# Spreading the gates of a mixture of experts: two chunks by DMA, two by early products, and the experts' second layer gated out of PSUM

## The chip, the cores and the metric

The kernel is written for one core of a Trainium2 chip. The metric is the device time of one execution in microseconds. Engines are named as in the profile: PE (TensorE), DVE (VectorE), ACT (ScalarE), POOL (GpSimd), SP (SyncE).

## The reference

A small audio tower for 64 sequences, cut into 45 tokens of 64 features each (8 sequences and 2 halves share a chunk). Everything is float32. Layer norms stand between the stages.

```python
h = _L0_tok_ref(x, ...)                       # patches @ W, layer norm
h = h + _L0_attn_ref(_layernorm(h), ...)      # softmax attention, batch norm, relu
h = h + _L0_ffn_ref(_layernorm(h), ...)       # top-1 of 32 experts, 16 hidden
h = h + _L1_attn_ref(_layernorm(h), ...)      # phases by tanh, cos/sin scores, causal
h = h + _L1_ffn_ref(_layernorm(h), ...)
```

The change is in the last one:

```python
h = relu(x @ eW1[e] + eb1[e])        # 4 experts, 64 -> 128
h = relu(h @ eW2[e] + eb2[e])        # 128 -> 64
o = h @ eW3[e] + eb3[e]              # 64 -> 64
shared = relu(relu(x @ sW1 + sb1) @ sW2 + sb2) @ sW3 + sb3
topv, topi = top_k(softmax(x @ gW + gb), 2)
out = shared + sum(softmax(topv)[k] * o[topi[k]] for k in range(2))
```

## The kernel before, in words

The tokens lie in 4 chunks `c` of 360 columns (8 sequences of 45 tokens). The 128 partitions are two halves `h` of 64 features; each half holds its own sequences. PSUM has 8 banks. A list by hand, `held`, says which tile takes which bank after which, so a product waits (`claim`) until the tile before it in its bank is drained. Each engine runs a list of calls in an order written out by hand. An instruction waits on semaphores for its inputs (`arrived`: the bank is filled; `evacuated`: it is drained).

The last stage works so. `gate_logits(c)` gives the gate scores of a chunk, and VectorE turns those of a group `g` of two chunks, in some 25 small operations from `gate_bias` to `gates_lo`, into four weights per token (zero for the experts not chosen). `gate_rows(c)` turns them by products with the identity into rows of PSUM, `gates_out` copies these to `gT`. The float32r format of `gT` holds fewer bits, so a weight is kept as a high and a low row. `gate_spread(c, i)` multiplies `gT` by a 0/1 matrix `gsel` and so spreads the weights of half `i // 2` and of the experts of pair `i % 2` over 128 partitions, one expert per 64.

`expert_first(c, x)`, `expert_out` and `expert_second(c, i)` give the two layers; `second_out(c, i)` on ScalarE adds the bias `eb2`, clips at zero and writes `e2`. `gated(c, i)` on VectorE multiplies the spread gates in PSUM by `e2` and writes `ge`. `shared_third(c)` opens the bank of `fin` with the gated bias of the third layer (`b3s` by `gT`) and the shared branch, `expert_third(c, i)` adds the third layer on `ge`, `finish(c)` adds the rest and SP stores the chunk.

Other names in the steps: `keys_out` (GpSimd) writes the keys of the first attention, which `scores(c)` needs; `add_h01` (GpSimd) adds two inputs of the residual; `router_bias` opens the bank of the router's logits; `centre_early` and `centre_late` are the two halves of a layer norm's centring, the second of which waits for `relu` or `clip_y` after the batch norm. `phase_tanh` and the sines on ScalarE come before `scores_pair`.

Of the kernel before, what the change touches and what calls it, by code (L numbers as in the profile page):

```python
# [19 lines left out]
TT = 60  # L20
# [30 lines left out]
    ("eW3", 2 * D), ("eB3", P), ("gsel", HALVES * 2 * P),  # L51
# [14 lines left out]
def psum_plan():  # L66

    held = [  # L70
        ["setup", ("tok", 0), "fold1", ("var1", 1), ("var1", 3), ("pv", 0), ("cen2", 0), ("var2", 2), ("oh", 0), ("hid",
        0, 6), ("hid", 1, 3), ("hid", 2, 4), ("oh", 3), ("hid", 3, 4), ("k1", 0), ("k2", 0), ("hid", 3, 3), ("ret", 1),
# [12 lines left out]
        ("lg", 3), ("hid", 1, 5), ("hid", 0, 7), ("hid", 2, 6), ("hid", 3, 1), ("v3", 1), ("hid", 3, 2), ("st", 0),  # L85
# [6 lines left out]
        [("tok", 3), ("cen1", 3), ("q", 3), ("v", 1), ("pv+", 1), ("cen2", 2), ("hid", 0, 5), ("hid", 1, 0), ("hid", 1,  # L92
# [11 lines left out]
    ]  # L104
    plan = {}
    for b, tiles in enumerate(held):
        released = 0
        for use, tile in enumerate(tiles):
            plan[tile] = (b, use, released, tiles[use - 1] if use else None)
            released += not tile[0].endswith("+")  # L110
    return plan


def audio_tower_kernel(nc, xblk, wpack, out):
    plan = psum_plan()
    each = range(CHUNKS)
    with ExitStack() as ctx:
# [53 lines left out]
        b3s = sb("b3s", P, dt=F32R)  # L171
        router_bs = sb("router_bs", HALVES * NE, dt=F32R)
# [3 lines left out]
        e2 = sb("e2", 2, 4, CW)  # L176
# [9 lines left out]
        gp = sb("gp", CHUNKS, NT, P, dt=F32R)  # L186

        hl, x3, xk = q, x2, e2[:, 0]
# [742 lines left out]
        def _(act):  # L931
# [133 lines left out]
            def second_out(c, i):  # L1065
                t = ("e2", c, i)
                arrived(act, t)
                if c >= 2:
                    evacuated(act, ("g", c - 2, i))
# [990 lines left out]
```

## Time and profile before

| | |
|---|---|
| time, median of 3 runs | 138.85 us (138.07 to 140.56) |
| the profiled execution | 138.76 us, span 137.0 us |
| PE busy | 131.7 us, 96% |
| DVE busy | 93.1 us, 68% |
| ACT busy | 84.6 us, 62% |
| POOL busy | 30.5 us, 22% |
| moved by DMA | 5.55 MB |

The span is that of the engines' work; the time is what the device reports for the whole execution. A float32 product appears as two records per matmul, a float32r one as one. Busy is the union of an engine's records, and the ends of matmuls are modelled, so for PE the distance from one start to the next says more than the duration.

### The profile page before, as it was taken

To read this page: it belongs to the slowest core of one execution; us is meant where nothing else is said; L and a number is where in the kernel's file an instruction comes from. 1 tells how busy PE (TensorE), PEld (TensorE's weight loads), DVE (VectorE), ACT (ScalarE), POOL (GpSimd) and SP (SyncE) were. 2 spreads that over 40 slices of the span, in tenths; PEclk is the share of its full clock that TensorE was granted. 3 is DMA by queue.
4 is the path that set the end of the run, shared out by engine and by line. 5 is a ranking of instruction groups with operands and counts; after the bars stand their busy time and mean duration, and the time that the engine had idled before them with its cause. 6 is when DMAs were issued, how large, how long until landed. Compare 5 with 4: busy or idle time off the path is not lost.

```text
span 137.0 us, 3825 instructions
## 1 busy us (share of the span) xinstructions
PE 131.7 (96%) x1510; PEld 81.1 (59%) x1510; DVE 93.1 (68%) x236; ACT 84.6 (62%) x174; POOL 30.5 (22%) x45
## 2 busy tenths in 40 slices
PE   6899999999999999999999999999999999999991
PEld 6844665897545867445465733657665677445650
DVE  0004779999656959765758444799966789957853
ACT  3038896645479763425898428999978996352400
POOL 5000049899902300870000001300000310000000
PEclk9999999999999999999999999999999999999999
DMA  4998000000000000000000000000000000000303
GB/s 90 411 467 366 0 5 0 5 0 0 7 2 0 5 0 0 0 5 0 0 5 0 5 0 0 7 0 5 5 2 0 5 0 0 5 0 0 110 0 108
DMA packets 1602, 5.55 MB, mean 40 GB/s; under 512 B 177, under 2 KB 817, under 8 KB 1457
## 3 DMA queue, kind: packets, MB, share of 16 engines
q1 hardware_dynamic: 1440, 4.93, 9.3%
q10 hardware_dynamic: 144, 0.38, 0.8%
q8 instruction: 12, 0.20, 0.6%
q14 instruction: 6, 0.04, 0.1%
HBM read 4.57 MB, written 0.74 MB: 39 GB/s over the span
## 4 chain that ended last, share of the span: by engine, by line
PE 86%; DVE 8%; ACT 2%; issue 1%; DVEq 0%
PE psum L520 8%; PE psum L373 8%; PE psum L666 8%; PE psum L652 5%; PE psum L500 5%; PE psum L330 4%; PE psum L692 3%; PE psum L532 3%; PE psum L704 3%; PE psum L510 2%; PE psum L674 2%; DVE e L1430 2%; PE psum L685 2%; PE psum L348 2%; PE psum L548 2%; PE psum L503 2%
## 5 line engine op out<-in xcount | busy, mean ns | idle before, releaser
L1297 POOL TENSOR_TENSOR xl<-x,xh 128x360 fp32r<-128x360 f32 x4 | 3.5, 887 | 45.9 <-DVE xh L1495 45.6
L373 PE MATMUL psum<-sq,W 128*128 128x360 f32 x32 | 12.7, 490 | 0.3 <-ACT sq L939 0.3
L945 ACT ACTIVATE rstd<-psum,eps 128x360 f32<-128x360 f32 x20 | 11.2, 558 | 2.8 <-PE psum L373 1.6
L666 PE MATMUL psum<-hid,W 128*64 128x360 f32 x64 | 12.6, 475 | 0.0
L520 PE MATMUL psum<-hid,W 128*64 128x360 f32 x64 | 12.3, 485 | 0.0
L1518 DVE TENSOR_SCALAR hid<-psum 128x360 f32<-128x360 f32 x17 | 8.5, 526 | 4.9 <-PE psum L510 4.9
L939 ACT ACTIVATE sq<-psum 128x360 f32<-128x360 f32 x16 | 7.4, 464 | 6.5 <-PE psum L348 4.8
L1070 ACT ACTIVATE e<-psum,W 128x360 f32<-128x360 f32 x16 | 8.4, 559 | 4.5 <-PE psum L666 4.3
L1013 ACT ACTIVATE hid<-psum 128x360 f32<-128x360 f32 x15 | 6.5, 471 | 7.1 <-PE psum L510 7.1
L1700 DVE TENSOR_SCALAR hid<-psum,W 128x360 f32<-128x360 f32 x19 | 10.3, 583 | 0.6 <-PE psum L655 0.6
L1388 DVE TENSOR_TENSOR x<-psum,rstd 128x360 f32<-128x360 f32 x16 | 8.3, 529 | 3.5 <-ACT rstd L949 3.3
L949 ACT ACTIVATE rstd<-rstd 128x360 f32<-128x360 f32 x20 | 9.9, 503 | 0.4
L1708 DVE TENSOR_TENSOR ge<-psum,e 128x360 f32<-128x360 f32 x16 | 7.7, 526 | 2.4 <-PE psum L674 2.3
L652 PE MATMUL psum<-xh,e1s 64*128 64x360 f32 x64 | 8.7, 349 | 0.0
L500 PE MATMUL psum<-xh,w1s 64*128 64x360 f32 x64 | 8.6, 345 | 0.0
L1284 POOL TENSOR_SCALAR e<-x 128x360 f32<-128x360 f32 x4 | 4.5, 1113 | 16.9 <-DVE x L1388 16.6
L373 PEld LDWEIGHTS psum<-sq,W 128*128 128x128 f32 x32 | 5.3, 188 | 4.4 <-issue 1.9
L666 PEld LDWEIGHTS psum<-hid,W 128*64 128x64 f32 x64 | 4.6, 136 | 4.6 <-issue 3.0
L1291 POOL TENSOR_TENSOR xl<-x,xh 128x360 fp32r<-128x360 f32 x4 | 3.7, 935 | 14.7 <-ACT xh L1000 7.6
L1378 DVE SCALAR_TENSOR_TENSOR z<-psum,tokW_centred,rstd 128x360 f32<-128x360 f32 x4 | 2.4, 592 | 6.7 <-ACT rstd L949 6.6
L1063 ACT ACTIVATE hid<-psum,W 128x360 f32<-128x360 f32 x13 | 6.7, 565 | 0.3 <-PE psum L655 0.2
L500 PEld LDWEIGHTS psum<-xh,w1s 64*128 64x128 f32 x64 | 5.3, 184 | 2.4 <-issue 1.6
(206 smaller groups left out, 305.0 us busy)
## 6 DMA issues: line engine op xcount, KB each, us to landing
W<-wpack SPq DMA_DIRECT2D x1, 2410.0 KB, 11.0
X<-xblk SPq DMA_DIRECT2D x3, 368.0 KB, 5.6
out<-X SPq DMA_DIRECT2D x4, 180.0 KB, 1.9
W<-wpack SPq DMA_DIRECT2D x1, 451.0 KB, 5.1
X<-xblk ACTq DMA_DIRECT2D x1, 368.0 KB, 4.0
W<-wpack SPq DMA_DIRECT2D x1, 129.5 KB, 3.7
```

The source lines that it names most:

```text
L373: mm(ps(t), w("mean"), sq[:, c, :], start=True, stop=True).then_inc(full(t), 1)
L500: mm(ps(pair[h]), w1s[half[h], i, m, :], xh[half[h], c, :], start=(i == 0), stop=False)
L520: last = mm(ps(t, half[h]), w("W2", m * D, D), hid[:, c % 2, h * MT + m, :], start=False, stop=(m == MT - 1))
L652: mm(ps(pair[h]), e1s[half[h], i, x * P:(x + 1) * P], x4h[half[h], c, :], start=(i == 0), stop=False)
L666: last = mm(ps(t, half[j]), w("eW2", x * D, D), hid[:, c % 2, h * EX + x, :], start=True, stop=True)
L945: f(rstd[:, c, :], ps(t), ACT.Ln, bias=eps[:, 0:1]).then_inc(free(t), 1)
L949: f(rstd[:, c, :], rstd[:, c, :], ACT.Exp, scale=-0.5).then_inc(rstd_ready[i], 1)
L1070: f(e2[:, c % 2, i, :], ps(t), ACT.Relu, bias=w("eb2", i % 2, 1)).then_inc(free(t), 1)
L1388: tt(by_batch(dst[:, c, 0:CW]) if i > 1 else xa[:, c, :, 0:TOK], by_batch(ps(t)), by_batch(rstd[:, c, :]), ALU.mult).then_inc(free(t), 1)
L1518: ts(hid[:, c % 2, i, :], ps(t), 0.0, None, ALU.max).then_inc(free(t), 1)
L1700: ts(hid[:, c % 2, h * EX + x, :], ps(t), w("eb1", x, 1), 0.0, ALU.add, ALU.max).then_inc(free(t), 1)
L1708: tt(ge[:, c % 2, i, :], ps(t), e2[:, c % 2, i, :], ALU.mult).then_inc(free(t), 1)
```

## The change

The weights of the gates of chunks 0 and 1 (`SENT = 2`) are no longer spread by products. After `gate_rows(c)` eight rows of PSUM, now holding each weight in full, are copied to the partitions 32 to 39 of `q` (`gate_rows_out`). SP then sends each row by a DMA to 64 partitions of a new buffer `gsp`: sixteen DMAs, two for each `(c, i)`. For chunks 2 and 3 `gate_spread` stays, and `spread_out` copies its product to `gsp`.

`gated` now reads the second layer out of PSUM. Since relu(a + b) g = max(a, -b) g + b g, it computes max(a, -eb2) times the spread gate in one instruction, and the term b g goes into the third layer's bias: `third_bias` computes `eb2` by `eW3` once, `third_bias_out` adds it to `eB3`, GpSimd splits the sum into high and low. `second_out` on ScalarE and its buffer `e2` are gone.

```diff
-        e2 = sb("e2", 2, 4, CW)
+        gsp = sb("gsp", 2, 4, CW)
+        SENT = 2
+        gp2 = sb("gp2", SENT, NT, P, dt=F32R)
@@ SP
+            def spread_gates(c, i):
+                sp.wait_ge(rows_ready[c], 1)
...
+                for j in range(2):
+                    row = 32 + 2 * i + j
+                    sp.dma_start(gsp[half[j], c % 2, i, :],
+                                 q[row:row + 1, c, 0:CW].rearrange("p (o n) -> p o n", o=1).broadcast_to([1, D, CW]))\
+                        .then_inc(spread[c][i], 16)
+            spread_gates(0, 0)
+            spread_gates(0, 2)
+            spread_gates(0, 1)
+            spread_gates(0, 3)
+            spread_gates(1, 0)
+            spread_gates(1, 2)
+            spread_gates(1, 1)
+            spread_gates(1, 3)
+            store(0)
@@ PE, gate_rows
-                    last = mm(bank[plan[t][0]][:, 2 * u * TT:2 * (u + 1) * TT], gp[:, c, u, :],
-                              ident_r[:, :].rearrange("p (s t) -> p s t", s=2)[:, :, 0:TT], start=True, stop=True)
+                    last = mm(at, gp[:, c, u, :], columns, start=True, stop=(c >= SENT))
+                    if c < SENT:
+                        last = mm(at, gp2[:, c, u, :], columns, start=False, stop=True)
+            def third_bias():
+                pe.wait_ge(w_loaded[2], 16)
+                claim(pe, "b3p")
+                b = bank[plan["b3p"][0]]
+                for h in range(HALVES):
+                    for pair in range(2):
+                        for r in (0, D):
+                            last = mm(b[r:r + 2 * HALVES * EX, D * (1 - h):D * (2 - h)],
+                                      w("eb2s", (pair * 2 + h) * 2 * HALVES * EX, 2 * HALVES * EX),
+                                      w("eW3", pair * D, D), start=(pair == 0), stop=(pair == 1))
+                last.then_inc(full("b3p"), 1)
@@ ACT
+            def gate_rows_out(c):
+                t = ("gt", c)
+                arrived(act, t)
+                f(q[32:40, c, 0:CW], ps(t, slice(32, 40)), ACT.Copy).then_inc(rows_ready[c], 1)
-            def second_out(c, i):
+            def spread_out(c, i):
...
-                f(e2[:, c % 2, i, :], ps(t), ACT.Relu, bias=w("eb2", i % 2, 1)).then_inc(free(t), 1)
+                f(gsp[:, c % 2, i, :], ps(t), ACT.Copy).then_inc(free(t), 1)
@@ POOL
+                for t in (gp, gp2):
+                    pool.memset(t[:, :, :, :].bitcast(F32), 0.0).then_inc(gp_clear, 1)
@@ DVE
+            def third_bias_out():
+                arrived(dve, "b3p")
+                b = bank[plan["b3p"][0]]
+                ts(least2[:, :], w("eb2"), -1.0, None, ALU.mult)
+                for r in (0, D):
+                    rows = slice(r, r + 2 * HALVES * EX)
+                    last = tt(b3f[rows, :], b[rows, 0:P], w("eB3", rows=rows), ALU.add)
             def gated(c, i):
-                t = ("g", c, i)
+                t = ("e2", c, i)
                 arrived(dve, t)
-                evacuated(dve, ("e2", c, i))
+                if c < SENT:
+                    dve.wait_ge(spread[c][i], 32)
+                else:
+                    evacuated(dve, ("g", c, i))
...
-                tt(ge[:, c % 2, i, :], ps(t), e2[:, c % 2, i, :], ALU.mult).then_inc(free(t), 1)
+                stt(out=ge[:, c % 2, i, :], in0=ps(t), scalar=least2[:, i % 2:i % 2 + 1], in1=gsp[:, c % 2, i, :],
+                    op0=ALU.max, op1=ALU.mult).then_inc(free(t), 1)
@@ the orders of PE, ACT, DVE and POOL and the list of banks are written anew, for example on PE
-            centre_early(0)
-            router_bias(0)
+            router_bias(3)
             bn_average()
+            third_bias()
```

On GpSimd, just after the fill of constants, `keys_out` (TENSOR_SCALAR, of `x`) and `add_h01` (`h<-h,x`) stood ahead of the casts of the router's bias, the identity and the first weights:

```order
L1284 TENSOR_SCALAR e<-x 128x360 x2
L1278 TENSOR_TENSOR h<-h,x 128x360
L1284 TENSOR_SCALAR e<-x 128x360
L1278 TENSOR_TENSOR h<-h,x 128x360
L1284 TENSOR_SCALAR e<-x 128x360
L1264 CAST router_bs<-W 64x64
L1271 TENSOR_TENSOR router_bs<-W,router_bs 32x64
L1264 CAST ident_b<-W 128x128
L1264 CAST w1s<-W 128x512
```

Now:

```order
L1332 TENSOR_SCALAR gsp<-x 128x360
L1312 CAST router_bs<-W 64x64
L1319 TENSOR_TENSOR router_bs<-W,router_bs 32x64
L1312 CAST ident_b<-W 128x128
L1312 CAST w1s<-W 128x512
L1332 TENSOR_SCALAR gsp<-x 128x360 x3
```

The second to fourth `keys_out` moved behind four operations on weights, and `add_h01` farther back.

On TensorE around the batch norm (`bn,W` is its average, `h,W` `centre_early`, `q,W` `centre_late`, `router_bs,ones` `router_bias`) before:

```order
L455 MATMUL psum<-h,W 128x360
L466 MATMUL psum<-router_bs,ones 128x192
L450 MATMUL psum<-bn,W 128x2
L455 MATMUL psum<-h,W 128x360
L466 MATMUL psum<-router_bs,ones 128x192
L455 MATMUL psum<-h,W 128x360 x2
L459 MATMUL psum<-q,W 128x360 x2
```

Now:

```order
L480 MATMUL psum<-h,W 128x360
L491 MATMUL psum<-router_bs,ones 128x192
L475 MATMUL psum<-bn,W 128x2
L679 MATMUL psum<-W 16x64 x8
L480 MATMUL psum<-h,W 128x360 x3
L484 MATMUL psum<-q,W 128x360 x2
L491 MATMUL psum<-router_bs,ones 128x192
L398 MATMUL psum<-sq,W 128x360 x2
```

`third_bias` (`psum<-W 16x64`) came in, and one `router_bias` moved behind the second `centre_late`.

On TensorE at the end of the kernel, from the second group's `gate_rows` (`ident_r,gp`) on; `route,gsel` is `gate_spread`, `route,b3s` and `h,W` are `shared_third`, `hid,W` is `expert_second`, `ge,W` is `expert_third`. Before, up to the last run of `expert_third`:

```order
L639 MATMUL psum<-ident_r,gp 128x120 x6
L674 MATMUL psum<-route,gsel 128x360
L666 MATMUL psum<-hid,W 64x360 x2
L692 MATMUL psum<-ge,W 64x360 x2
L666 MATMUL psum<-hid,W 64x360 x4
L692 MATMUL psum<-ge,W 64x360
L666 MATMUL psum<-hid,W 64x360 x2
L674 MATMUL psum<-route,gsel 128x360 x8
L682 MATMUL psum<-route,b3s 128x360
L685 MATMUL psum<-h,W 64x360 x2
L682 MATMUL psum<-route,b3s 128x360
L685 MATMUL psum<-h,W 64x360 x2
```

Now, up to the last five `expert_third`:

```order
L666 MATMUL psum<-ident_r,gp 128x120 x6
L707 MATMUL psum<-hid,W 64x360 x2
L715 MATMUL psum<-route,gsel 128x360 x3
L723 MATMUL psum<-route,b3s 128x360
L726 MATMUL psum<-h,W 64x360 x2
L715 MATMUL psum<-route,gsel 128x360 x5
L707 MATMUL psum<-hid,W 64x360 x2
L723 MATMUL psum<-route,b3s 128x360
L726 MATMUL psum<-h,W 64x360 x2
L707 MATMUL psum<-hid,W 64x360 x6
L733 MATMUL psum<-ge,W 64x360 x3
L707 MATMUL psum<-hid,W 64x360 x2
```

The eight spreads moved from behind `expert_second` to before it, and one `shared_third` stands in their midst.

## Rows read from the trace of the kernel before

**Rows 1.** The page: busy us (share) by engine, and TensorE's clock in 40 slices.

```profile
PE 131.7 (96%) x1510; PEld 81.1 (59%) x1510; DVE 93.1 (68%) x236; ACT 84.6 (62%) x174; POOL 30.5 (22%) x45
PEclk9999999999999999999999999999999999999999
```

**Rows 2.** Waits of TensorE: total us, times, longest us.

```profile
PE psum L704 <- DVE still L1716: 1.1, 1, 1.1
...
PE psum L373 <- ACT sq L939: 0.3, 1, 0.3
...
PE psum L459 <- ACT q L990: 0.2, 1, 0.2
```

**Rows 3.** Chain in order of time, 43 to 58 us: start us, us, what.

```profile
45.47 0.50 PE psum L475 x12
...
49.11 0.76 PE psum L520 x4
...
55.13 1.97 PE psum L520 x12
```

**Rows 4.** Timeline of TensorE, 120 to 130: start us, us, instructions [idle before].

```profile
123.29 0.78 PE L639 MATMUL psum<-ident_r,gp 128*128 128x120 f32 x6
123.90 0.38 PE L674 MATMUL psum<-route,gsel 128*128 128x360 f32 x1
...
127.99 1.59 PE L674 MATMUL psum<-route,gsel 128*128 128x360 f32 x8
129.42 0.33 PE L682 MATMUL psum<-route,b3s 128*128 128x360 f32 x1
```

**Rows 5.** Timeline of TensorE, 23 to 40.

```profile
23.06 1.46 PE L394 MATMUL psum<-e,q 64*64 64x45 f32 x64
...
25.17 1.05 PE L407 MATMUL psum<-Wvl,x 128*128 128x128 f32 x8
...
31.11 0.66 PE L419 MATMUL psum<-W,e 128*128 128x128 f32 x4
31.97 0.66 PE L419 MATMUL psum<-W,e 128*128 128x128 f32 x4 [0.20 <-DVE e L1430]
...
36.71 1.48 PE L455 MATMUL psum<-h,W 128*128 128x360 f32 x4
38.17 0.87 PE L459 MATMUL psum<-q,W 128*128 128x360 f32 x2
39.19 0.87 PE L459 MATMUL psum<-q,W 128*128 128x360 f32 x2 [0.15 <-ACT q L990]
```

**Rows 6.** Timeline of GpSimd, 19 to 28: the keys, and the casts.

```profile
19.01 2.31 POOL L1284 TENSOR_SCALAR e<-x 128x360 f32<-128x360 f32 x2 [16.61 <-DVE x L1388]
...
25.74 0.23 POOL L1264 CAST router_bs<-W 64x64 fp32r<-64x64 f32 x1
...
26.98 0.62 POOL L1264 CAST w1s<-W 128x512 fp32r<-128x512 f32 x1
```

**Rows 7.** Chain, 86 to 99: the second `gate_logits` and `scores_pair(1)`.

```profile
86.62 0.45 PE psum L612 x12
...
97.07 1.08 PE psum L582 x64
```

**Rows 8.** Timeline of ScalarE: the last sine ahead of `scores_pair(1)`.

```profile
96.28 0.60 ACT L1023 ACTIVATE x<-x,W 128x360 f32<-128x360 f32 x1
```

**Rows 9.** Timeline of VectorE, 94 to 104: two of the gate chain, one other.

```profile
94.53 0.20 DVE L1596 TENSOR_TENSOR gc<-gc,W 128x48 f32<-128x48 f32 x1
94.65 0.59 DVE L1535 SCALAR_TENSOR_TENSOR x<-x,W 128x360 f32<-128x360 f32 x1
...
103.91 0.26 DVE L1687 TENSOR_TENSOR gp<-gsum,gp 128x96 fp32r<-128x96 f32 x1
```

**Rows 10.** The page's queues; DMAs to landing; SP's timeline of one issue.

```profile
q1 hardware_dynamic: 1440, 4.93, 9.3%
...
out<-X SPq DMA_DIRECT2D x4, 180.0 KB, 1.9
...
1.17 0.43 SPq L292 DMA_DIRECT2D X<-xblk  x1
```

More of the change, by code:

```diff
@@ L851, in _ @@
[L851 to L863 removed]
+            expert_first(0, 2)
+            expert_first(1, 0)
+            shared_second(1)
@@ L864, in _ @@
+            expert_first(1, 1)
+            expert_second(0, 0)
+            expert_second(0, 2)
+            expert_first(1, 2)
+            scores_pair(1)
+            expert_first(0, 3)
             gate_rows(0)
             gate_rows(1)
+            expert_first(1, 3)
+            retrieve_pair(1)
+            expert_second(1, 0)
+            expert_second(0, 1)
+            centre(4, h3, 2)
+            shared_third(0)
+            variance_and_centre(4, 2, h3, 3)
+            expert_second(0, 3)
@@ L866, in _ @@
+            expert_third(0, 0)
             variance(4, 3)
-            gate_spread(0, 0)
-            gate_spread(0, 2)
-            gate_spread(1, 0)
+            expert_third(0, 2)
+            expert_second(1, 2)
+            gate_logits(2)
             expert_second(1, 1)
-            expert_second(1, 3)
-            gate_logits(2)
-            expert_second(0, 3)
+            expert_third(0, 1)
             gate_logits(3)
             shared_first(1)
+            expert_third(0, 3)
+            expert_second(1, 3)
@@ L888, in _ @@
-            shared_third(0)
-            expert_second(3, 0)
             shared_third(1)
@@ L918, in _ @@
             gate_spread(2, 3)
-            shared_third(2)
+            expert_second(3, 0)
             shared_third(3)
+            expert_second(3, 2)
+            expert_second(2, 3)
+            expert_second(3, 1)
+            expert_third(3, 0)
+            expert_third(3, 2)
             expert_third(2, 0)
+            expert_second(3, 3)
             expert_third(2, 2)
             expert_third(2, 1)
-            expert_third(3, 0)
-            expert_third(3, 2)
             expert_third(2, 3)
@@ L1116, in _ @@
             bn_deviation()
+            weighed_out(3)
             relu(0)
-            weighed_out(3)
             relu(1)
@@ L1207, in _ @@
-            second_out(0, 2)
-            second_out(1, 0)
-            expert_out(0, 3, 0)
-            expert_out(0, 3, 1)
-            expert_space(1)
+            gap_tanh(0)
+            expert_out(1, 1, 0)
+            s2_out(1, 1)
             expert_out(1, 2, 1)
             expert_out(1, 2, 0)
-            gap_tanh(0)
+            expert_out(0, 3, 1)
+            expert_out(0, 3, 0)
+            gate_rows_out(0)
+            expert_out(1, 3, 1)
+            gates_out(0)
             act.preload_act_table_set(LN_EXP)
-            s2_out(0, 0)
+            expert_out(1, 3, 0)
@@ L1233, in _ @@
             s1_out(3)
-            gate_exponent(1)
             expert_space(2)
+            expert_out(2, 0, 1)
+            expert_out(2, 0, 0)
+            s2_out(3, 1)
+            s2_out(3, 0)
             expert_out(2, 1, 0)
-            expert_out(2, 2, 1)
-            expert_out(2, 2, 0)
-            expert_space(3)
-            expert_out(3, 1, 0)
-            expert_out(2, 3, 1)
-            s2_out(2, 0)
-            expert_out(3, 2, 0)
-            gap_exp(1)
-            second_out(3, 0)
@@ L1246, in _ @@
-            second_out(2, 0)
-            expert_out(3, 3, 0)
-            second_out(2, 2)
-            second_out(3, 2)
-            s2_out(3, 1)
-            second_out(3, 1)
-            second_out(2, 1)
-            second_out(2, 3)
-            second_out(3, 3)
+            expert_space(3)
+            expert_out(3, 0, 1)
+            expert_out(2, 3, 1)
+            expert_out(3, 1, 0)
+            expert_out(2, 1, 1)
+            expert_out(3, 1, 1)
+            gap_exp(1)
+            expert_out(3, 2, 0)
@@ L1256, in _ @@
+            expert_out(3, 3, 0)
+            expert_out(3, 2, 1)
+            expert_out(2, 2, 0)
+            expert_out(3, 3, 1)
+            gates_out(2)
+            spread_out(2, 0)
+            spread_out(2, 2)
+            spread_out(3, 0)
+            spread_out(2, 3)
+            spread_out(3, 1)
         @block.gpsimd
@@ L1314, in _ @@
             keys_out(0)
-            keys_out(1)
-            add_h01(0)
-            keys_out(2)
-            add_h01(1)
-            keys_out(3)
             cast(router_bs[half[0], :], "routerb", half[0])
@@ L1323, in _ @@
             cast(w1_hi, "W1")
+            keys_out(1)
+            keys_out(2)
+            keys_out(3)
             remainder(w1_lo, "W1", slice(0, P), w1_hi)
@@ L1734, in _ @@
             normalise(1, x1, 2)
-            query_out(1)
+            normalise(1, x1, 3)
             row_max(0)
             row_shift(0)
-            normalise(1, x1, 3)
             row_max(1)
@@ L1765, in _ @@
             bn_scale()
+            add_h1(0)
+            third_bias_out()
             scale_y(2)
@@ L1768, in _ @@
             scale_y(3)
-            add_h1(0)
             clip_y(3)
@@ L1897, in _ @@
             gate_shift(1)
[L1898 to L1903 removed]
+            finish(0)
+            gated(1, 1)
+            gate_sum(1)
+            gate_inverse(1)
+            gated(1, 3)
+            gate_share(1)
+            top_share(1)
+            s2_out(2, 0)
+            top_marks(1)
+            s2_out(2, 1)
             expert_space(3)
             expert_out(3, 0, 0)
[L1906 to L1912 removed]
+            expert_space(2)
+            expert_out(2, 2, 1)
+            expert_out(2, 3, 0)
             top_ranks(1)
[L1914 to L1917 removed]
             top_rank(1)
@@ L1936, in _ @@
             gates_lo(1)
-            gated(0, 3)
-            gated(1, 3)
             gates_out(3)
-            finish(0)
-            s2_out(3, 0)
-            gates_out(2)
             finish(1)
-            gated(3, 0)
-            gated(3, 2)
             gated(2, 0)
             gated(2, 2)
+            spread_out(2, 1)
+            gated(3, 0)
+            spread_out(3, 2)
+            gated(3, 2)
             gated(2, 1)
+            gated(2, 3)
             gated(3, 1)
+            spread_out(3, 3)
             gated(3, 3)
-            gated(2, 3)
             finish(2)
@@ L2041, in pack_weights @@
         put("eb2", a["L1_ffn_eb2"][x][:, None], D * (x % 2), x // 2)
+        for h in range(HALVES):
+            for r in range(2):
+                put("eb2s", a["L1_ffn_eb2"][x][:, None], D * (x % 2), (((x // 2) * 2 + h) * 2 + r) * HALVES * EX + h * EX + x)
     return pack
```

463 lines of the change are left out of this document (233 added, 230 removed), and 52 rows, old and new, of the table held.

## The prediction

> **What bounds the kernel now.** I read the busy shares first: TensorE 96% of the span, VectorE 68%, ScalarE 62%, GpSimd 22%, and the granted clock in the top tenth in all forty slices, which is the 2.4 GHz level [rows 1]. Then the waits of TensorE: five, 2.3 us in all, the longest of 1.1 us at the very start [rows 2]. A busy TensorE is not one at its peak, so I checked the steady pace in the chain: twelve pieces of the second expert layer's kind take 1.97 us, four take 0.76 [rows 3]. That is 0.151 us a piece and 0.16 us once per run. The once is paid wherever the tile shape of the matmuls changes (128x64 after 64x128 and so on), not where the number type does. With such paces the whole stream is explained but for about 1.8 us of true waits: 0.42 us before the last transposes, 0.25 and 0.41 us at the two first late centrings after the batch norm [rows 5], 0.33 us before a third-stage variance at 85.75, of which the waits name 0.3 [rows 2], and two of 0.2 us in the last fifteen microseconds, where runs of `expert_second` and `expert_third` take that much more than their paces. So this is a TensorE stream with few holes. Relieving ScalarE and VectorE gains those holes at most; what counts is the TensorE work itself and the new waits.
>
> **TensorE work, part by part.** The profiled execution took 138.76 us for a span of 137.0, 0.09 below the median of 138.85; I sum against 138.76.
>
> Removed: eight of sixteen `gate_spread` products. Eight in a row take 127.99 to 129.42, when `shared_third` starts, 0.18 us each [rows 4]: -1.44.
>
> Added: six accumulating products in `gate_rows`. Six of the kind take 123.29 to 123.90, 0.10 each [rows 4]: +0.61.
>
> Added: `third_bias`, eight products with 64 moving columns. The trace has none with 16 output rows. Six 64-column products (twelve pieces) take 0.50 us, 0.083 each: 0.67 [rows 3]. From above, four with 128 columns (eight pieces) take 1.05, so half, 0.13 each, for 64 columns: 1.05 [rows 5]. I take 0.67, the row with the same column count; nothing excludes less, 0.4, if narrow weights load faster.
>
> Order: I counted neighbours of different tile shape in both orders, 95 before and 98 after, two of the three around `third_bias`. 3 x 0.16 = +0.50.
>
> Sum of work: -1.44 + 0.61 + 0.67 + 0.50 = +0.34 us. The removal is eaten by what replaces it. If every old wait vanished and no new one came, the time would be 138.76 + 0.34 - 1.84 = 137.3.
>
> **Waits, in order of time.** *Keys on GpSimd.* Before, the second `keys_out` follows the first at once, both done at 21.32, 1.15 us each [rows 6]. Now the four operations that took 25.74 to 27.60 (1.9 us with their gaps) stand between the first and the second; both `add_h01` go behind the fourth. Second keys then end near 23.3, third near 24.4. `scores(1)` and `scores(2)` run back to back from 23.06 and need them at 23.06 and 23.75 [rows 6]: a wait of 0.3, then 0.45 more, 0.75 in all. VectorE's row maxima hang on these scores, and softmax and batch norm are a VectorE chain there, so the delay is not caught up before the batch norm. The cover ahead, VectorE relieved of one `query_out` (0.5), is already used by moving `normalise(1, x1, 3)` forward.
>
> *Batch norm.* The old waits of 0.25 and 0.41 sat behind ScalarE's `relu(0)` and `relu(1)` [rows 5]. `third_bias` now fills that hole, and `weighed_out(3)` runs ahead of `relu(0)`, while ScalarE waits for VectorE's scale. I leave no wait. `third_bias_out` puts three small VectorE operations (about 0.8 us) and `add_h1(0)` before `scale_y(2)`; that then ends near 40.3, and TensorE reaches `centre_late(2)` only at 41.3.
>
> *Routing, 43 to 87.* Work as before in another order; I keep the 0.33 at 85.75 and put nothing in; both orders are full there, and an unseen wait goes into the range.
>
> *First gates.* I count from the end of `gate_logits(1)`, 87.07 before. `scores_pair(1)` came 10.0 us later [rows 7], and the last sine it needs ended at 96.88, 9.8 us after that mark [rows 8]. Now four ScalarE copies (three `expert_out`, one `s2_out`) stand before that sine where one stood; three more at 0.45 give 11.2. TensorE, by its paces, arrives at 10.7: a wait of 0.5. VectorE's gate chain ended at 104.17, 17.1 us after the mark, because nothing hurried it [rows 9]. Now TensorE reaches `gate_rows(0)` after 12.4 us of work. Its operations summed by 0.24 us for a small dependent one, 0.12 for one slipped between others (94.53 to 94.65) and 0.50 for a wide one [rows 9] give 13.3: up to 0.9 us of wait instead of 0.5. I take 0.5 and keep 0.9 for the range.
>
> *Gated products.* `second_out` leaves ScalarE sixteen times (0.45 to 0.56 each), and eight `spread_out` come, five there and three on VectorE. `gated` gets a per-row scalar, beside TensorE like all of VectorE's work here. The second gate chain has 10.8 us of TensorE work over it (from `gate_logits(3)` to `gate_rows(2)`) and by the same costs needs 10.1: covered, by 0.7 us. After the last gate rows fill, at 123.90, TensorE had 10.1 us of work; it now has 10.0, in another order, and VectorE's last `gated` is ready 0.5 us ahead of the last `expert_third`. The two old waits of 0.2 go. What follows the last product (`finish`, then a store of 1.9 us) stays.
>
> *DMAs.* Sixteen transfers of 92 KB on SP's queue. One issue takes 0.43 us, a store of 180 KB lands in 1.9 us [rows 10]. From the same mark, the gate rows start at +13.4, chunk 0's are full at +14.3, and ScalarE's small copy behind two `expert_out` is done at +14.85. The first spread (two DMAs) then lands at +17.6 and each later one 0.86 us on, the last at +23.6. Adding TensorE's paces, `expert_third(0, 0)` is wanted at +21.3, and behind `finish(0)` VectorE wants the seventh spread, `gated(1, 1)`, at +27.3. Hidden, with 3 us to spare at both, at this price.
>
> **Sum.** 138.76 + 0.34 (work) - 1.84 (old waits) + 0.75 (keys) + 0.5 (sines) + 0.33 (stays) = 138.84. I predict 138.8 us, no change.
>
> **Rivals.**
> 1. *The narrow source makes the DMAs slow; slower.* Each DMA reads one row of one partition 64 times. No row of this trace reads a single partition. One engine moved its data at 4.93 MB / (9.3% of 16 x 137 us) = 24 GB/s [rows 10], so a 1440-byte piece costs 0.06 us. Sixteen side by side give 0.24 us per DMA, below the issue time; one at a time 64 x 0.06 = 3.8 us. It decides at 0.75 us per DMA: fourteen must be through by +27.3, or `gated(1, 1)` waits with the second gate chain queued behind it on VectorE, and TensorE's `gate_rows(2)` behind that. At 3.8 us: 14 x 3.05 = 43 us more, 182 us; if two are read side by side, 1.9 each, 16 us more, 155 us. For it: all rows of `q` used are neighbours, and the old trace has only 128-partition transfers. Against it: nothing in the trace, either. 0.24, spread from 141 to 182.
> The Trainium skill, "SBUF — State Buffer", section "Door 1: The DMA port swizzle", says that DMA bandwidth goes by how many of 16 ports the partitions reach, eight partitions to a port, and measured 27.6 GB/s for partitions 0 to 3. Rows 32 to 35 would be one port and 36 to 39 another; an estimate by that page is 92 KB / 27.2 GB/s = 3.4 us per DMA, near the slow end of this rival. No run so far shows it for reads.
> 2. *The holes close; faster, but little.* The planner's order keeps TensorE full, the keys' casts turn out shorter, the sines come in time: 137.3 to 138.0. 0.12. It cannot reach 2% because the work is not less.
> 3. *VectorE's first gate chain is late by more than I count*, its small operations stretched by semaphore hops; each 0.1 us on 25 of them is 2.5 us at `gate_rows(0)`: 141.5 to 142. The chain's 17 us before speak for, its slack then against. 0.05.
> 4. *A gain that I do not see*, below 136: 0.04.
> The forecast itself has 0.55, 138.0 to 140.5.
>
> **Numbers.** A measurement of this kernel tells apart about 2%, 2.8 us (runs lay between 138.07 and 140.56). The range runs from the floor of work less rounding, 137.0, into the first rival until under 2 in 10 is left out: 152; outside are 0.04 below and about 0.15 above. The likeliest case alone: 137.3 to 140.5. Faster by over 2%: 0.04; within: 0.67; slower: 0.29.
>
> **What would show it.** `third_bias` about 0.7 us on TensorE; `gate_rows` for two chunks 1.2 us; waits before `scores(1)`, `scores(2)` and `scores_pair(1)`; TensorE's idle column under 3 us; sixteen `gsp` DMAs landing within 3 us of issue, and VectorE's waits on them none. Wrong if the `gsp` DMAs land 4 us or more after issue and TensorE's `expert_third` waits for `gated`, or if the order hides a wait in the routing stage.

## The result: 167.6 us, a fifth slower, outside the range

| | before | changed |
|---|---|---|
| time, median (lowest to highest) | 139.7 us (138.07 to 140.59), 4 runs | 167.58 us (167.34 to 168.03), 4 runs |
| ratio, 95% interval | | 1.209 (1.2055 to 1.2126) |
| the profiled execution | 138.76 us, span 137.0 | 167.48 us, span 165.5 |

Most kernels here have executions that take some 2 us longer than their others; a ratio compares the quicker ones of the two kernels alone, and of the runs below the profile of e8 and the second time of e2 are of longer ones.

The forecast was 138.8 us and its range ended at 152. The slices of the page say at once where to look; each digit is a fortieth of the span, 4.1 us, and they answer to [rows 1].

```profile
PE   7899989999999999999999999718494385699993
PEclk9999999999999999999999999965858655589999
DMA  5991000000000000000000001896787777000102
GB/s 144 444 444 80 4 0 4 0 6 2 4 0 0 6 0 0 4 0 4 4 0 0 4 4 9 26 42 47 44 39 46 42 41 54 17 4 0 47 0 89
```

Up to the 25th slice the kernel runs as before. Then three things come together: the DMA engines are 60% to 90% busy and yet move only 26 to 54 GB/s, TensorE has holes, and its granted clock leaves the top tenth. The queues and issues answer to [rows 10]:

```profile
q1 hardware_dynamic: 2720, 6.44, 25.7%
gsp<-q SPq DMA_DIRECT2D x16, 90.0 KB, 8.9
out<-X SPq DMA_DIRECT2D x4, 180.0 KB, 1.9
```

The store of 180 KB still lands in 1.9 us; a spread of half the bytes takes 8.9. The waits name it. First VectorE's, then TensorE's (total us, times, longest), of which there were 2.3 us in all before [rows 2]:

```profile
DVE ge L1806 <- DMA gsp<-q: 30.6, 7, 7.9
```

```profile
PE psum L385 <- DVE ge L1806: 4.5, 1, 4.5
PE psum L707 <- DVE ge L1806: 4.3, 2, 2.3
PE psum L733 <- DVE ge L1806: 3.5, 1, 3.5
PE psum L693 <- issue: 3.2, 1, 3.2
...
PE psum L419 <- POOL gsp L1332: 0.5, 1, 0.5
PE psum L419 <- DVE q L1457: 0.3, 1, 0.3
```

TensorE's waits are 18.8 us in all, less than what was lost. The rest shows as busy time (143.6 us, before 131.7), as the same matmuls take longer at the lower clock.

The timeline of VectorE, only the gated products of chunks 0 and 1, gives the pace:

```profile
110.10 0.59 DVE L1806 SCALAR_TENSOR_TENSOR ge<-psum,least,gsp 128x360 f32<-128x360 f32 x1 [5.67 <-DMA gsp<-q]
115.08 0.59 DVE L1806 SCALAR_TENSOR_TENSOR ge<-psum,least,gsp 128x360 f32<-128x360 f32 x1 [4.39 <-DMA gsp<-q]
119.02 0.59 DVE L1806 SCALAR_TENSOR_TENSOR ge<-psum,least,gsp 128x360 f32<-128x360 f32 x1 [3.35 <-DMA gsp<-q]
128.37 1.09 DVE L1806 SCALAR_TENSOR_TENSOR ge<-psum,least,gsp 128x360 f32<-128x360 f32 x2 [7.87 <-DMA gsp<-q]
132.36 0.59 DVE L1806 SCALAR_TENSOR_TENSOR ge<-psum,least,gsp 128x360 f32<-128x360 f32 x1 [2.90 <-DMA gsp<-q]
136.73 0.59 DVE L1806 SCALAR_TENSOR_TENSOR ge<-psum,least,gsp 128x360 f32<-128x360 f32 x1 [2.68 <-DMA gsp<-q]
141.47 0.59 DVE L1806 SCALAR_TENSOR_TENSOR ge<-psum,least,gsp 128x360 f32<-128x360 f32 x1 [3.78 <-DMA gsp<-q]
```

From the first to the last lie fourteen transfers and 31.4 us, 2.24 us per transfer of 92,160 bytes (64 times a row of 1440), 41 GB/s. Each gated product waits for its own pair of transfers. SP itself is held up too: its sixteen issues fill 33.8 us, where one had taken 0.43 [rows 10], so the queue holds back the engine that issues. As SP waits for nothing else between two issues, the transfers set their own pace, whatever TensorE does:

```profile
101.53 33.80 SPq L306 DMA_DIRECT2D gsp<-q  x16
```

### The profile page after: what moved, and what is told of

It reads as the page before. It is cut to its first block, busy times and chain, and to the rows that moved or that the text cites. A ratio compares the mean times of both kernels' runs of the same rounds, so it can differ in the third digit from the quotient of the medians.

```text
span 165.5 us, 3864 instructions
## 1 busy us (share of the span) xinstructions
PE 143.6 (87%) x1524; PEld 86.0 (52%) x1524; DVE 88.9 (54%) x228; ACT 87.1 (53%) x180; POOL 31.8 (19%) x48
## 4 chain that ended last, share of the span: by engine, by line
PE 68%; SPq 13%; DMA 5%; issue 4%; ACT 3%; POOL 2%; DVE 2%; POOLq 0%; DVEq 0%
SPq L306 13%; PE psum L545 7%; DMA gsp<-q 5%; PE psum L693 5%; PE psum L707 5%; PE psum L398 5%; PE psum L525 4%; PE psum L355 3%; PE psum L654 3%; PE psum L745 3%; PE psum L733 2%; PE psum L432 2%; PE psum L535 2%; PE psum L557 2%; PE psum L696 2%
## 5 line engine op out<-in xcount | busy, mean ns | idle before, releaser
L1806 DVE SCALAR_TENSOR_TENSOR ge<-psum,least,gsp 128x360 f32<-128x360 f32 x16 | 9.0, 590 | 33.4 <-DMA gsp<-q 30.6
L707 PE MATMUL psum<-hid,W 128*64 128x360 f32 x64 | 15.9, 564 | 4.3 <-DVE ge L1806 4.3
L1105 ACT ACTIVATE hid<-psum,W 128x360 f32<-128x360 f32 x23 | 11.8, 566 | 7.9 <-PE psum L696 7.7
L1345 POOL TENSOR_TENSOR xl<-x,xh 128x360 fp32r<-128x360 f32 x4 | 3.5, 884 | 59.5 <-ACT xh L1029 33.4
L693 PE MATMUL psum<-xh,e1s 64*128 64x360 f32 x64 | 10.9, 421 | 3.2 <-issue 3.2
L733 PE MATMUL psum<-ge,W 128*64 128x360 f32 x32 | 10.6, 535 | 3.5 <-DVE ge L1806 3.5
L979 ACT ACTIVATE rstd<-psum,eps 128x360 f32<-128x360 f32 x20 | 11.1, 557 | 4.4 <-PE psum L398 4.1
L545 PE MATMUL psum<-hid,W 128*64 128x360 f32 x64 | 12.1, 484 | 0.0
L693 PEld LDWEIGHTS psum<-xh,e1s 64*128 64x128 f32 x64 | 6.9, 236 | 7.0 <-issue 6.7
L733 PEld LDWEIGHTS psum<-ge,W 128*64 128x64 f32 x32 | 3.8, 152 | 7.8 <-DVE ge L1806 4.6
L385 PE MATMUL psum<-sq,W 64*64 64x360 f32 x16 | 3.9, 570 | 4.5 <-DVE ge L1806 4.5
L1332 POOL TENSOR_SCALAR gsp<-x 128x360 f32<-128x360 f32 x4 | 4.5, 1112 | 16.8 <-DVE x L1452 16.6
## 6 DMA issues: line engine op xcount, KB each, us to landing
W<-wpack SPq DMA_DIRECT2D x1, 2442.0 KB, 11.1
```

Of the source, the lines that this page charges most:

```text
L545: last = mm(ps(t, half[h]), w("W2", m * D, D), hid[:, c % 2, h * MT + m, :], start=False, stop=(m == MT - 1))
L693: mm(ps(pair[h]), e1s[half[h], i, x * P:(x + 1) * P], x4h[half[h], c, :], start=(i == 0), stop=False)
L707: last = mm(ps(t, half[j]), w("eW2", x * D, D), hid[:, c % 2, h * EX + x, :], start=True, stop=True)
L733: last = mm(ps(t, half[1 - h]), w("eW3", pair * D, D), ge[:, c % 2, i, :], start=False, stop=(pair == 1))
L979: f(rstd[:, c, :], ps(t), ACT.Ln, bias=eps[:, 0:1]).then_inc(free(t), 1)
L1105: f(hid[:, c % 2, h * EX + x, :], ps(t), ACT.Relu, bias=w("eb1", x, 1)).then_inc(free(t), 1)
```

## The experiments

Pace below is the distance from the gated product (0, 0) to (1, 3) over the fourteen transfers between them, or, where VectorE hardly waits, SP's sixteen issues divided by sixteen (an upper bound). Rate and share of the DMA engines are those of 106 to 114 us. "32 apart" is the distance between the partitions that one transfer reads.

| kernel | what a transfer of 90 KB reads | pace, us | GB/s | share | VectorE's waits | time, ratio to before |
|---|---|---|---|---|---|---|
| e3 | 1 partition, 64 times; all of 32 to 35 | 3.47 | 26 | 0.85 | 48.4 | 188.07, 1.358 |
| changed | 1 partition; of 32 to 39 | 2.24 | 40 | 0.80 | 30.6 | 167.58, 1.209 |
| e5 | 4 partitions, 32 apart, 16 times each | 1.68 | 58 | 0.24 | 19.9 | 156.80, 1.125 |
| e2 | 1 partition; sixteen spread out | 1.31 | 73 | 0.84 | 15.7 | 152.01 (150.64 and 153.39) |
| e9 | 4 partitions, 20 apart | 0.96 | 101 | 0.27 | 7.5 | 143.62, 1.038 |
| e8 | 8 partitions, 16 apart, 8 times each | 0.73 | 126 | 0.45 | 2.9 | 141.41, 1.011 |
| e10 | 2 rows in memory, 64 times each, 180 KB | 1.89 per 90 KB | 47 | 0.13 | 25.8 | 161.49, 1.167 |
| e7 | a row in memory, 64 times | 0.72 | 119 | 0.40 | 6.1 | 141.25, 1.014 |
| e1 | 64 partitions, once each | 0.68 | 114 | 0.49 | 1.4 | 139.47, 1.008 |

### The source of the transfers

```diff
-  q[row:row + 1, c, 0:CW].rearrange("p (o n) -> p o n", o=1).broadcast_to([1, D, CW])
+  q[half[j], c, 0:CW]                          # e1_wide_source
-  row = 32 + 2 * i + j
+  n = 8 * c + 4 * (i % 2) + 2 * (i // 2) + j   # e2_sixteen_groups
+  row = 4 * (n % 8) + 64 * (n // 8)
+  row = 32 + (2 * i + j) % 4                   # e3_one_group
```

> Edit: each of the sixteen transfers reads 64 partitions of q into its 64 partitions of gsp, where it read one partition 64 times. Bytes (90 KB each), number, issue order, semaphores and everything behind them stay; the gates of the first two chunks are then other data, so the output is not the reference's. Theory T (the narrow source sets the pace: all bytes come out of one partition per transfer): the pace of 2.24 us per transfer goes, at most 0.5 us each, the gated products start near where their operands allow, and the time falls to 139 to 142 us. Rival R1 (the price is per transfer or per descriptor from SBUF to SBUF, whatever the source): pace 2.24 us, 167 us as changed. Rival R2 (the 64 partitions written are what is slow): as R1, 167 us. If the clock's fall at 105 us is a second cause of its own and not a consequence of the waits, the time stays above 142 us although no wait on the transfers is left.

> Edit: each transfer still reads one partition 64 times, but the sixteen rows lie in sixteen different groups of four partitions (0, 4, 8, ..., 28, 64, ..., 92) instead of in two groups (32 to 39); the gates of the first two chunks are other data, so the output is not the reference's. T in the form 'neighbouring partitions share a way out and the transfers queue for it': the transfers run beside each other, 141 to 150 us. T in the form 'one partition per transfer is slow by itself, and transfers do not overlap': 167 us as changed. R1 and R2: 167 us.

> Edit: the rows of all transfers come from partitions 32 to 35, where they came from 32 to 39; again other gates in the first two chunks, so the output is not the reference's. If the two groups 32 to 35 and 36 to 39 served transfers side by side in the changed kernel, the pace doubles to 3.4 to 4.5 us per transfer and the time is 185 to 205 us. If they did not overlap, or the source does not matter (R1, R2), 167 us.

Measured: 139.47 us (ratio 1.008, 1.0043 to 1.0117), 150.64 and 153.39 us for e2's two runs, and 188.07 us (ratio 1.358, 1.3503 to 1.365). With the source widened, and the number, bytes, destination and order of the transfers kept, VectorE's waits on them are 1.4 us and TensorE's are gone; that rules out a price per transfer and a price of the destination. The granted clock is 1.00 again, so its fall followed from the waits and was no second cause. e3 shows the dependence from the other side, 26.6 GB/s when all rows lie in one group of four partitions:

```profile
106.00:114.00 8.00, 3.05 (x19) 1.04 (x19) 1.13 (x3) 2.14 (x4) 0.00 (x0) 0.94 0.85 26
```

(Its columns are busy time and count of PE, PEld, DVE, ACT and POOL, the granted clock, the share of the DMA engines and GB/s.) In e2 each transfer has a group to itself and the pace is 1.31; the first time, 150.6, which is that of the profile, is at the upper end of the 141 to 150 of T's first form and far from the 167 of its second. One transfer is still bound to one way out of SBUF (a way out is here whatever neighbouring partitions share), and by the rates only 73 / 26.6 = 2.7 transfers run beside each other; why not more stays open. The changed kernel's two groups reach 41 of the 53 GB/s that two could give. The three spans lie near where the waits put them: beside e1, e2, the changed kernel and e3 have 14.3, 29.2 and 47.0 us more of waits on the transfers and 11.4, 28.0 and 48.4 us more of span.

### The rest of the change without transfers

`e4_products` spreads all gates by products; it calls eight more `gate_spread`, one at a time between steps of other kinds from `retrieve_pair(1)` on, and moves a few of those steps, such as `expert_second(0, 3)`.

```diff
-        SENT = 2
+        SENT = 0
-            spread_gates(0, 0)
...
+            gate_spread(0, 0)
             expert_second(1, 0)
+            gate_spread(0, 2)
             centre(4, h3, 2)
...
+            spread_out(0, 0)
             gated(0, 0)
```

> Edit: no transfer is left; the gates of all four chunks are spread by the products of gate_spread and evicted early (16 instead of 8 evictions), and everything else of the change stays: gating out of PSUM, third_bias, the new shapes and orders of the engines. If the transfers carry the whole loss, this is before plus the terms that the prediction counted for the rest: third_bias 0.67, shape changes 0.50, the keys' wait 0.3 to 0.75, no gate_spread saved: +1.5 to +1.9, so 140.5 to 141.8 us beside a before of 139.7. Rival: the rest of the change costs as well (8 more evictions on DVE and ACT ahead of the gated products, or the reordered lists), 143 to 150 us. If it is at 139.7 or under, the terms for the rest were too high.

Measured: 142.27 us, 1.0264 (1.0217 to 1.0311), 3.6 us more than before, where I had expected 1.5 to 1.9. TensorE's waits are the old ones and the 0.7 for keys and query; the timeline shows where work was added:

```profile
103.13 0.83 PE L699 MATMUL psum<-hid,W 128*64 128x360 f32 x4
103.92 0.40 PE L707 MATMUL psum<-route,gsel 128*128 128x360 f32 x1
104.36 0.82 PE L365 MATMUL psum<-X,W 64*64 64x360 f32 x4
```

From one start to the next a lone `gate_spread` takes 0.44 here, where eight in a row took 0.18 each [rows 4]: alone between products of other tile shapes it brings a change of shape with it, which my expectation left out. An estimate: eight times the 0.26 us between the two are 2.1 us, about what is missing; no run tries it apart. So e4 isn't a clean measure of the rest; e1 is. What e4 does show is that the loss of 28 us needs the transfers.

### Copies of the rows

`e5_four_copies` has the same products of `gate_rows` write the rows to four places, and `e6_copies_keys` undoes the casts ahead of the keys in it. `e7_through_dram` stores the rows in the device's memory and reads them there.

```diff
-  step = 4 if 2 * g < SENT else 8
+  step = 2 if 2 * g < SENT else 8              # e5: high parts in eight blocks
-  tt(sums[:, tiles, 4:5, :], gates, parts[:, :, 0:1, :], ALU.subtract)
+  tt(sums[:, tiles, 2:16:4, :], gates, parts[:, :, 2:16:4, :], ALU.subtract)
-  f(q[32:40, c, 0:CW], ps(t, slice(32, 40)), ACT.Copy)
+  f(q[:, c, 0:CW], ps(t), ACT.Copy)
-  row = 32 + 2 * i + j
+  row = 16 + 2 * i + j
-  q[row:row + 1, ...].broadcast_to([1, D, CW])
+  q[row:P:32, ...].broadcast_to([4, D // 4, CW])
+  keys_out(1); keys_out(2); keys_out(3)        # e6: moved ahead of the casts
+  sp.dma_start(scratch[c], q[32:40, c, 0:CW])  # e7: twice, ahead of the spreads
+  scratch[c, row - 32:row - 31, :].broadcast_to([D, CW])
```

> Edit: the eight gate rows of chunks 0 and 1 come out of the same TensorE products in four copies, at partitions 16, 48, 80 and 112 and the seven after each, so that each transfer reads four partitions sixteen times each instead of one partition 64 times; the row evictions copy all 128 partitions. Bytes and number of transfers stay. By T (pace by the groups of four neighbouring partitions that are read: one group 3.47 us per transfer, two groups 2.24, 16 groups one at a time 1.31, 64 partitions at once 0.68): four groups per transfer, eight in all, give at most 3.47 / 4 = 0.87 us and 0.44 us when neighbours in the queue run side by side; the waits of the gated products stay under 3 us in all (e1_wide_source had 1.4), and the time is e1_wide_source's 139.5 plus 0.3 to 0.6 for the longer gates_hi and gates_lo on VectorE: 139.3 to 141.5. Rival: a transfer that repeats a partition is slow however many it repeats (one per transfer was 1.31 even from 16 groups): then 1.3 to 2.2 us per transfer, 150 to 167.

> Edit: e5_four_copies with GpSimd's keys_out of all four chunks ahead of the casts, as in the kernel before. The prediction priced the keys' wait at 0.75 us; the trace of the changed kernel shows 0.46 for it and 0.28 on VectorE's query. If the wait is on the path, e6 is 0.4 to 0.75 us faster than e5; if the first 87 us end at the same point anyway (the trace has gate_logits(1) at 86.96 with the wait, 87.07 before without), nothing, or the casts come late and the router's products wait instead: up to 0.5 us slower.

> Edit: the eight gate rows of each of chunks 0 and 1 are first stored in the device's memory (one transfer of 11.25 KB per chunk), and the sixteen transfers read them there, each row 64 times, into 64 partitions of gsp as before. If SBUF's narrow source is what is slow (T), the source in memory is not limited so, the pace falls to 0.55 to 0.9 us, and what is added is one landing of 1.9 us ahead of the first transfer: DVE waits 2 to 4 us for the first gated product, 140 to 143 us. If repeated reads of one short row are slow wherever it lies, 150 to 167.

Measured: e5 156.8 us, 1.125 (1.1168 to 1.1332); e6 157.81, 1.1331 (1.1244 to 1.1418); e7 141.25, 1.0144 (1.0006 to 1.0282). e7 fell where expected, and it holds the fix: a row read 64 times from memory (0.72 us) is nearly as quick as 64 partitions of SBUF (0.68), and of the 6.1 us that VectorE waits, the extra landing ahead among them, 0.7 us reach TensorE. e5 missed by over 15 us; four groups at once should have been fast. Its DMA engines were at 0.24 only:

```profile
106.00:114.00 8.00, 4.70 (x23) 1.40 (x22) 1.18 (x2) 3.16 (x7) 0.00 (x0) 1.00 0.24 58
```

Two readings fit: the transfer was shared out to 4 of the 16 engines and these were the limit, or partitions 32 apart share a way out, so that there were two. The next three kernels were to tell.

e6 moved the keys' wait instead of removing it. Of its waits two are new beside e5's: 0.25 us on a query ahead of `scores(2)`, and one behind the softmax:

```profile
PE psum L444 <- DVE e L1494: 0.8, 1, 0.8
```

The second `gate_logits` starts at 86.80 in e6, at 86.53 in e5, so nothing was gained, and the intervals of the two ratios overlap. The keys' wait stood ahead of a VectorE chain that would have made TensorE wait anyway.

### Engines or ways out

```diff
-  q[row:P:32, ...].broadcast_to([4, D // 4, CW])            # e5, row = 16 + 2 * i + j
+  q[row:P:16, ...].broadcast_to([8, D // 8, CW])            # e8_eight_copies, row = 2 * i + j
+  q[row:row + 61:20, ...].broadcast_to([4, D // 4, CW])     # e9_four_ways, row = 16 + 2 * i + j
-  scratch[c, row - 32:row - 31, :].broadcast_to([D, CW])    # e7
+  scratch[c, 2 * i:2 * i + 2, :].rearrange("r (o n) -> r o n", o=1).broadcast_to([2, D, CW])   # e10_dram_pairs
```

> Edit: as e5_four_copies, but the gate rows come in eight copies, 16 partitions apart, and each transfer reads eight partitions eight times each. e5's waits on the transfers were 19.8 us at 1.68 us per transfer, and its transfers' packets (64 of 1440 bytes each) were short (median 64 ns, where the changed kernel's had a tail of 750 to 840 ns) while the 16 DMA engines were busy at 0.2 only: its transfers were shared out to 4 of the 16 engines, one for each partition that is read, and not held up by the source. Theory E (a transfer from SBUF is shared out by the partitions that its source names: 4 of 16 engines in e5, 16 packets in a row on each, 105 ns per packet): eight engines, eight packets each, 0.84 us per transfer, the waits fall to 3 to 7 us, 141 to 144 us. Theory P (the four partitions of e5 shared two ways out of SBUF, at 0.87 us per transfer and way... so 1.7): eight partitions here have four ways out by the same reckoning, 0.87 us or less, so about the same time; e9 tells the two apart. If neither, the pace stays at 1.3 to 1.7 and the time at 150 to 157.

> Edit: as e5_four_copies, four partitions read sixteen times each, but 20 apart instead of 32 apart (16, 36, 56, 76 for the first row); these hold other data than the gates, so the output is not the reference's. The Trainium skill's page SBUF — State Buffer, section Door 1: The DMA port swizzle, puts partitions 32 apart on one port; by it e5 read through two ports per transfer and e9 reads through four. Theory P (port): pace 0.9 us or less, 141 to 144 us. Theory E (four partitions named, so four DMA engines, 16 packets each): the pace stays at 1.6 to 1.8 us, 155 to 158 us as e5.

> Edit: e7_through_dram with one transfer of 180 KB for both halves of a gated tile: eight issues instead of sixteen, each reading two rows 64 times into 128 partitions. If issues or landings set the remaining waits of e7 (6 us in all, of which 1.8 is the first), each pair comes 0.3 to 0.5 us sooner and the time is e7's 141.25 less 0 to 1: 140.2 to 141.3. If a transfer whose source names two rows is shared out to two engines only (theory E carried to memory), 64 packets in a row on each: 6 us per pair and 175 us or more.

Measured: e8 141.41 us, 1.0114 (1.0073 to 1.0156); e9 143.62, 1.0381 (1.0342 to 1.0419); e10 161.49, 1.1672 (1.1644 to 1.170). The windows of e9 and of e10:

```profile
106.00:114.00 8.00, 7.76 (x65) 3.65 (x64) 3.04 (x7) 4.26 (x10) 1.77 (x2) 1.00 0.27 101
```

```profile
106.00:114.00 8.00, 3.64 (x14) 1.08 (x14) 1.19 (x2) 1.42 (x3) 0.00 (x0) 0.73 0.13 47
```

Nothing differs between e5 and e9 but the distance, 32 or 20 partitions, and the rate goes from 58 to 101 GB/s at nearly the same share of the engines, 0.24 and 0.27. The packets on SP's queue say that both used the same number of engines. The first line is e5's, and e9's has the same count; the second is e8's:

```profile
q1 hardware_dynamic: 2528, 6.44, 12.2%
q1 hardware_dynamic: 2592, 6.44, 12.7%
```

The queue had 1440 packets before [rows 10]. The sixteen transfers add 64 + 16 packets each in the changed kernel, 64 + 8 in e8 and 64 + 4 in e5 and e9: 64 rows, and by this reading one more for each engine that takes part. So e5 was bound by its source, as theory P had it: two ways at 27 to 29 GB/s each. The Trainium skill, "SBUF — State Buffer", section "Door 1: The DMA port swizzle", has 16 ports of eight partitions each, with partitions 32 apart on the same port; the pair e5 and e9 agrees. The same section has 27.6 GB/s measured for partitions 0 to 3; e3's 26.6 GB/s agrees. Theory E, which I had preferred, was wrong for e5 but is true of something else: e9's share of 0.27 is about four engines of sixteen, and e10, whose source names two rows, has 0.13, two engines, and 47 GB/s. That is 24 to 25 GB/s an engine, so e9 was no longer bound by its four ways (at most 106 GB/s by e3's rate) but as much by its four engines. The pair of 180 KB took 3.78 us and not the 6 I had worked out, and the kernel 161.5 us and not 175 or more, because I had taken e5's 105 ns a packet for the engine's pace when it was the port's. e8 fell where both theories had put it. The Trainium skill, "DMA: Bandwidth & Descriptors", section "Why a DMA increments its semaphore by 16 and not by 1", says that the slowest dimension of the access patterns sets how many engines share a DMA; e9 and e10 agree.

### The clock

> Edit: the changed kernel with eight idle products (128x128 of zeros) on TensorE, put ahead of expert_first(2, 1), where TensorE stood idle for 3.2 us (138.9 to 142.2) waiting for the gated product (1, 3), and where its granted clock stayed at 0.50 until about 146. Theory C (the waits cost a second time, because the clock is halved for the work that follows the last of them: nine groups at 0.83 to 0.97 us of which half is clock, 4.4 us of work at half clock): the fillers keep TensorE at work from 133 on, the clock is back at 1.00 by 142, and 1.0 to 2.0 us go: 165.6 to 166.6 beside 167.6. Rival: the clock does not come back because the stretch before is not busy enough, and the time stays within 0.3 us of e12_as_changed; or the fillers run past 142.2 and cost up to 1 us.

> Edit: none, the changed kernel again, on the same chip as e11_kept_busy. Expected at 167.3 to 168.0 us, as before; e11 is compared with it.

The idle products stand ahead of `expert_first(2, 1)`, whose bank is free only when `gated(1, 3)` has drained it.

```diff
             shared_second(3)
+            keep_busy(("e1", 3, 0, 0), 8)
             expert_first(2, 1)
```

Measured: 166.29 us against 168.13, ratios to before 1.1971 (1.1932 to 1.201) and 1.2095 (1.203 to 1.2161), so 1.7 us by the ratios, and as much between the two profiled spans (163.6 and 165.3). The windows of the kernel with the fillers, then of the one without:

```profile
135.00:142.00 7.00, 6.85 (x26) 4.54 (x22) 1.64 (x5) 1.88 (x4) 0.00 (x0) 0.54 0.60 51
142.00:147.00 5.00, 5.00 (x49) 4.01 (x51) 4.55 (x18) 3.85 (x9) 0.00 (x0) 1.00 0.01 3
```

```profile
135.00:142.00 7.00, 4.00 (x12) 1.61 (x8) 1.21 (x4) 2.02 (x4) 0.00 (x0) 0.50 0.65 56
142.00:147.00 5.00, 4.58 (x38) 4.35 (x39) 3.75 (x11) 2.15 (x5) 0.00 (x0) 0.68 0.01 3
```

With TensorE at work through the wait, the clock granted right after it is 1.00 (2.4 GHz) instead of 0.68, part of that stretch being at 0.50 (1.2 GHz). From `expert_first(2, 1)` to `gate_rows(2)` it is 141.96 to 149.40 with fillers, 142.42 to 151.12 without: 7.44 and 8.70 us, so 1.3 of the 1.7 is the clock's. The other 0.5 was there before the fillers began (133.47 against 134.05) and looks like the spread between executions.

## Why the prediction was wrong, step by step

**What bounds the kernel now.** Right. TensorE's stream set the pace of the first 100 us after the change too.

**TensorE's work.** `third_bias` costs 0.56 us from its start to the next (below), predicted 0.67; six products of `gate_rows` had 0.10 each, now twelve take 100.13 to 101.59, 0.12 each, which makes +0.85 of the predicted +0.61.

```profile
23.30 0.68 PE L419 MATMUL psum<-gsp,q 64*64 64x45 f32 x32
24.43 0.68 PE L419 MATMUL psum<-gsp,q 64*64 64x45 f32 x32 [0.46 <-POOL gsp L1332]
36.17 0.63 PE L679 MATMUL psum<-W 128*16 128x64 f32 x16
36.73 2.08 PE L480 MATMUL psum<-h,W 128*128 128x360 f32 x6
```

**The keys.** Predicted 0.3 and 0.45; found 0.28, though on VectorE's query, and 0.46 on the keys: size right. What I got wrong is that it counts: it covers other waits, and e6, which has it removed, reaches the second `gate_logits` no sooner. In the changed kernel that step ends at 87.03, before it ended at 87.07 [rows 7], and with all of `third_bias` in the stretch, so something in the new order made good what the terms had added; which part did was not tried. e1, the same program up to there, has it at 86.44, so half a microsecond is spread between executions.

**Batch norm.** Right: no wait at `centre_late(0)` to `(2)`.

**First gates.** From the end of `gate_logits(1)` the scores came 11.1 us on (predicted 11.2), the gate chain ended at +13.0 (13.3), and ScalarE's copy had the rows of chunk 0 ready at 101.50, +14.5 (14.85). The first of these is right by luck. The last sine ended at 97.84, +10.8 and not +11.2, and TensorE came at +11.1 by its own work and not at +10.7: the trace shows no wait there, where the sum had 0.5.

**DMAs. This is the step that failed**, the sentence "Hidden, with 3 us to spare at both, at this price". The price was 0.43 us an issue, 0.86 a pair, a landing of 1.9. Measured: 4.48 us a pair, landing 8.9. `expert_third(0, 0)` was wanted at +21.3 and its product was gated at +23.1 only; `gated(1, 1)`, wanted at +27.3, came at +49.7. I had taken the landing from a store of 128 partitions [rows 10] and wrote that nothing in the trace spoke against it; nothing spoke for it either. The row nearest in bytes was not near in kind. The estimate of 3.4 us that rival 1 took from the Trainium skill, "SBUF — State Buffer", section "Door 1: The DMA port swizzle", was of the right size: e3, with all rows on one port, measured 3.47.

Rival 1 had the mechanism, and between its prices of 1.9 and 3.8 us per transfer lies the 2.24 that came. Its rule for the time is still short. With the measured price it gives 14 x (2.24 - 0.75) = 21 us more, 160 us, and 167.6 came. At `gated(1, 1)`, where the rule counts, it holds: +49.7 here, +27.8 in e1, 22 us later. But TensorE's `expert_first(2, 1)` needs the bank that `gated(1, 3)` drains, one pair of transfers further on, and after it comes the clock; both are in the next paragraph. The row of e1:

```profile
114.20 0.58 DVE L1805 SCALAR_TENSOR_TENSOR ge<-psum,least,gsp 128x360 f32<-128x360 f32 x1
```

**Where the 28.8 us over the forecast are.** Against e1, which is the changed kernel with that one price corrected, the span is 28.0 us longer (165.5 and 137.5). The rows of `expert_first(2, 1)` and `gate_rows(2)`, changed and then e1:

```profile
142.17 0.96 PE L693 MATMUL psum<-xh,e1s 64*128 64x360 f32 x4 [3.22 <-issue]
151.36 0.88 PE L666 MATMUL psum<-ident_r,gp 128*128 128x120 f32 x6
```

```profile
115.72 0.77 PE L692 MATMUL psum<-xh,e1s 64*128 64x360 f32 x4
123.35 0.88 PE L665 MATMUL psum<-ident_r,gp 128*128 128x120 f32 x6
```

26.45 us are lost up to the first, which is the transfers' pace (0.6 of it is the later start at the second `gate_logits`); 1.56 between the two, of which 1.3 is the clock by e11 and e12; the tail is the same to 0.1.

**The rest of the sum.** e1 is 1.1 us (0.6 to 1.6) above before, where I had 0.0. From the end of the second `gate_logits` to the end of the span it takes 137.5 - 86.44 = 51.1 us, before 137.0 - 87.07 = 49.9. Of this 0.7 lies ahead of `gate_rows(2)` and 0.4 behind it, where I had taken both old waits out. Which products it is was not tried. So the sum came within 1.1 us only because its errors cancel. It had +0.6 ahead of that mark (`third_bias`, two changes of shape, the keys, less the old waits), and the changed kernel and e1 came out at 0.0 and -0.6. It had -0.6 behind it, and e1 has +1.1.

**Did anything beat the kernel before?** No. Of the kernels that spread the true gates, e8 comes to 1.011 and e7 to 1.014; e1, free of the waits, is at 1.008. The removal of eight products (-1.44 by the rows of before) is paid for by the extra products of the rows (+0.85) and the third bias (+0.56), both measured, and by the changes of shape, which were only counted.

## What to carry to other kernels

A DMA that spreads one row of SBUF over many partitions is priced by its source: count the distinct ways out of SBUF that it reads, and do not price its bytes by a wide transfer. Where the only rows at hand are wide ones, treat the narrow price as the likely one. Read from memory instead, or from copies that do not all lie 32 partitions apart, and give the outermost dimension of the pattern many steps: two (e10) were too few, eight (e8) were enough here and 64 (e7) too. A wait that you remove from a chain of two engines may only uncover the next one: try it before you count it.

## What the runs showed of the hardware

- Reads of few partitions of SBUF: 26.6 GB/s from one group of four; 41 from two groups taken in turn; 55 to 58 from two at once inside a transfer; 70 to 73 from sixteen, one to a transfer; 96 to 101 from four at once on four engines.
- A DMA engine with 1440-byte packets moved 24 to 25 GB/s (e9, e10), and a pattern that names two, four or eight rows outermost used that many of them.
- The store into memory and the reads back (e7) put the first gated product at 105.53, e1, where it waited for no transfer, has it at 103.76: a detour of at least 1.8 us.
- A full queue holds up SP: 33.8 us for sixteen issues, 47.5 in e3, 10.9 in e1; one issue into an empty queue took 0.43.
- The halved clock outlasts the wait that brings it: in the changed kernel the groups behind the last wait stay at 0.90 us until 146, and later ones take 0.5 to 0.6; the granted clock is 0.50 from 142 to 146.
